# Seven products that nobody reads in each batch of the first layer's attention

## The chip, the cores and the metric

The kernel runs on one core of one Trainium2 chip. The metric is the device time of one execution in microseconds; of several runs the median counts. Times inside a run are counted from the start of the profiled span.

## What is computed

Two transformer layers over x (8 batches, 100 tokens, 256 features), each an attention over a context and a feed-forward part with a residual; the change touches only the first layer's attention:

```python
x = x + _L0_xattn_ref(_layernorm(x), ctx_512, Wq, Wkv_expand, Wout)
# inside: 16 heads of 16 features, causal mask, so that of the
# 1444 context rows only the first 100 are ever attended to
scores = einsum('bhqd,bhkd->bhqk', qh, kh) * inv_sqrt_d
attn = softmax(where(causal, scores, min))
out = einsum('bhqk,bhkd->bhqd', attn, vh).reshape(b, sq, H) @ Wout.T
```

Behind it come a mixture of 8 experts with top-1 routing and a shared expert, then in the second layer a latent attention over all 1444 context rows with rotary tables, and a quantised feed-forward part.

## The kernel before, in words

Every engine has its own written-out program, and semaphores join them. PE (TensorE) is the engine that the change touches. All operands of this part are float32, and a float32 product shows in the trace as two MATMUL and two LDWEIGHTS instructions; a transpose shows as one.

The first layer's attention is a pipeline over the 8 batches, in steps (`for step in range(B + 3)`, L840). Batch 0's scores are taken earlier (L768), then PE turns and multiplies weights for the second layer (L783 to L812). In one step PE does, in this order:

- the scores of batch b = step (`scores0`, L757 to L764): four groups g of four heads; the four products of a group use 32 rows of the array each (K = 32) and write 100 columns each into banks 0 to 3. The last one signals `s0_done`. DVE waits for it (L1673), adds the mask (L1677), takes the maximum (L1681), and ACT computes 16 exponentials (L1387);
- for batch step - 1, whose exponentials are done (`s0_exp`, L852): 16 transposes of the weights of attention (L861) in two halves, between which ACT copies the first half (L1351);
- four products (`qb_head`, L834) that fold weights for the second layer, into banks 0 to 3; ACT and DVE copy their results (L1351, L1715, L1716);
- the transposes of the earlier batches' output and normalised rows (L873, L882), and the router's logits (L825) into bank 6 from column 400;
- the values (L890): 16 products, one for each head, with a stationary operand of 100 columns and a moving one of 17, into columns 0 to 271 of bank 6. The last signals `pv0_done`, on which DVE divides by the sums (L1721, L1722);
- the output projection (L900) of the batch before into bank 7; on its signal DVE adds the residual (L1699), takes the statistics (L1701 to L1703), POOL the power (L605), and DVE normalises the rows (L1709) that L882 turns. On DVE, L1709 stands behind the mask and maximum of the next batch.

`mm` is the matmul of TensorE, `ident` a 128x128 identity in float32, `HT` is 400, `S` 100, `HG` and `NG` 4, `HD` 16.

Of the kernel before, what the change touches and what calls it, by code (L numbers as in the profile page):

```python
# [47 lines left out]
HT = T // 2  # L48
# [84 lines left out]
def l0_place(h):  # L133

    return HG * (h % 8 // 2) + 2 * (h // 8) + h % 2
# [7 lines left out]
def build(nc, x, ctx_in, wq0, wkv0, wout0, router, gate_up, down, sh_gate, sh_up, sh_down,  # L143
          wq1, kcq, kckv, wqr, wkr, wo1, fg, fu, fd, lnw, rope_q, rope_kc, rope_ks, out):
    with ExitStack() as ctx:
# [15 lines left out]
        def place(name, shape, dt=F32):  # L161
            at = cursor[0]
            cursor[0] += size_of(shape, dt)
            assert cursor[0] <= total, (name, cursor[0])
            return nc.alloc_sbuf_tensor_at(name, shape, dt, offset=slab_at + at)
# [3 lines left out]
        ident = place("ident", [128, 128])  # L169
# [170 lines left out]
        ps = ctx.enter_context(nc.psum_tensor("ps", [128, 8, 512], F32))  # L340
# [347 lines left out]
        def _(pe):  # L688
            mm, turn = nc.tensor.matmul, nc.tensor.transpose
# [9 lines left out]
            for n, src in ((0, wq_n), (2, wout_n)):  # L699
                if n == 2:  # L700
                    o = job_bank(1)
                    for r in range(4):
                        last = turn(o[0:CD, 128 * r:128 * r + 128], wkv_n[:, r, :], ident[:, :])
                    last.then_inc(w_turned, 1)
                o = job_bank(n)
                for c in range(DC):
                    for r in range(DC):
                        last = turn(o[:, (DC * c + r) * 128:(DC * c + r + 1) * 128],
                                    src[:, r, 128 * c:128 * c + 128], ident[:, :])
                last.then_inc(w_turned, 1)  # L710
            pe.wait_ge(ld_ctx0, 16)
            for n in (3, 4):
                o = job_bank(n)
                for j in range(4):
                    last = turn(o[0:CD, S * j:S * j + S], ctx0[:, 4 * (n - 3) + j, :], ident[0:S, 0:S])
# [3 lines left out]
            for c in range(DC):  # L719
                last = turn(o[:, NE * c:NE * c + NE], router_n[:, 128 * c:128 * c + 128], ident[0:NE, 0:NE])  # L720
            last.then_inc(w_turned, 1)
            for j in range(4):
                pe.wait_ge(xn_ready, 2 * j + 2)
                o = job_bank(6 + j)
                for c in range(DC):
                    for i in range(2):
                        last = turn(o[:, (2 * c + i) * S:(2 * c + i + 1) * S],
                                    xn[:, 2 * j + i, 128 * c:128 * c + 128], ident[0:S, 0:S])
# [10 lines left out]
            for n in range(2):  # L739
                pe.wait_ge(w_kept, 8 + 2 * n)  # L740
                for g in range(NG // 2):
# [4 lines left out]
                    for c in range(DC):  # L746
                        last = mm(o[:, 0:HT], wqT[:, c, 128 * g:128 * g + 128], xnT[:, c, HT * n:HT * n + HT],
                                  start=c == 0, stop=c == DC - 1)
# [5 lines left out]
                job += 1  # L754


            def scores0(b):  # L757

                tok = slice(S * b, S * b + S)
                for g in range(NG):  # L760
                    for i in range(HG):
                        p = slice(HS * i, HS * i + HS)
                        last = mm(ps[0:S, i, S * g:S * g + S], qT[p, g, tok], kT[p, g // 2, tok], start=True, stop=True)
                last.then_inc(s0_done, 1)  # L764

            pe.wait_ge(proj_kept_a, 8)
            pe.wait_ge(proj_kept_v, 8)
            scores0(0)  # L768
            pe.wait_ge(ld_st1, 48)
            pe.wait_ge(w_kept, 10)  # L770
            for j in range(NH // 2):
                last = turn(ps[:, 4, CD * j:CD * j + CD], wkr_n[:, 2 * j:2 * j + 2, :].rearrange("d h r -> d (h r)"), ident[0:CD, 0:CD])
# [49 lines left out]
            def logits(b):  # L822

                for c in range(DC):
                    last = mm(ps[0:S, 6, LG_AT + NE * b:LG_AT + NE * b + NE], xnT[:, c, S * b:S * b + S], routerT[:, c, :],  # L825
                              start=c == 0, stop=c == DC - 1)
                return last

            def qb_head(h):

                if h == 0:
                    pe.wait_ge(ld_st2, 32)
                for c in range(DC):
                    last = mm(ps[:, h % 4, QB * c:QB * c + QB], wq1_n[:, h, 128 * c:128 * c + 128], kcq_n[:, h, :],  # L834
                              start=True, stop=True)
                last.then_inc(qb_product, 1)
# [3 lines left out]
            for step in range(B + 3):  # L840
                if 1 <= step < B:

                    b = step
                    pe.wait_ge(s0_masked, b)
                    if b >= 2:
                        pe.wait_ge(qb_kept_a, b - 1)
                        pe.wait_ge(qb_kept_v, b - 1)
                    scores0(b)
                if 1 <= step <= B:

                    b = step - 1
                    pe.wait_ge(s0_exp, b + 1)  # L852
                    if b >= 2:
                        pe.wait_ge(o0_kept, b - 1)
                    if b >= 3:
                        pe.wait_ge(xn2_kept, b - 2)
                    for half in range(2):
                        if half:
                            pe.wait_ge(p0_kept, 2 * b + 1)
                        for j in range(8):  # L860
                            last = turn(ps[0:S, 4 + j // 4, S * (j % 4):S * (j % 4) + S],  # L861
                                        sm[b % 2][:, 8 * half + j, :], ident[0:S, 0:S])
                        last.then_inc(p0_turned, 1)
                    pe.wait_ge(s0_masked, min(step + 1, B))
                    qb_head(2 * b)
                    qb_head(2 * b + 1)
                    pe.wait_ge(p0_kept, 2 * b + 2)
                if 2 <= step <= B + 1:

                    b = step - 2  # L870
                    pe.wait_ge(ao_ready, b + 1)
                    for c in range(DC):
                        last = turn(ps[:, 4, S * c:S * c + S], ao[:, 128 * c:128 * c + 128], ident[0:S, 0:S])  # L873
                    last.then_inc(o0_turned, 1)
                if step >= 3:

                    b = step - 3
                    pe.wait_ge(xn2_ready, b + 1)
                    if b:
                        pe.wait_ge(xn2_kept, b)  # L880
                    for c in range(DC):
                        last = turn(ps[:, 5, S * c:S * c + S], xn[:, b, 128 * c:128 * c + 128], ident[0:S, 0:S])  # L882
                    last.then_inc(xn2_turned, 1)
                if 1 <= step <= B:

                    b = step - 1
                    if b >= 3:
                        logits(b - 3)
                    for h in range(NH):
                        last = mm(ps[0:S, 6, (HD + 1) * h:(HD + 1) * h + HD + 1], pT[:, l0_place(h), :], vaug[:, b, h, 0:HD + 1],  # L890
                                  start=True, stop=True)
                    last.then_inc(pv0_done, 1)
                if 2 <= step <= B + 1:

                    b = step - 2
                    pe.wait_ge(o0_kept, b + 1)
                    if b:
                        pe.wait_ge(x1_ready, b)
                    for c in range(DC):
                        last = mm(ps[0:S, 7, 0:D], oT[:, c, :], woutT[:, c, :], start=c == 0, stop=c == DC - 1)  # L900
                    last.then_inc(out0_done, 1)
# [3 lines left out]
            for b in range(B - 3, B):  # L905
                last = logits(b)
# [19 lines left out]
            for k in range(2 * FM):  # L926
                n, m = k // FM, k % FM
                if k >= 2:
                    pe.wait_ge(hs_ready, k - 1)
                for a, done in ((0, sg_done), (1, su_done)):  # L930
                    for c in range(DC):
                        last = mm(ps[:, 2 * (k % 2) + a, 0:HT], sgu[:, c, a, 128 * m:128 * m + 128],
                                  xnT[:, c, HT * n:HT * n + HT], start=c == 0, stop=c == DC - 1)
# [320 lines left out]
            for b in range(B):  # L1254
                for s in range(SLOTS):
                    k, u, at = SLOTS * b + s, PAIRS * b + s // LANE, s % LANE
# [844 lines left out]
```

## Time and profile before

| | us |
|---|---|
| runs | 1000.01, 1003.54, 989.32 |
| median | 1000.01 |
| profiled execution, its time | 991.17 |
| its span | 989.4 |
| mean granted clock of TensorE, share of full speed | 0.911 |
| PE busy in the span | 872.1 |
| DVE, ACT, POOL busy | 579.7, 416.8, 445.8 |

The span runs from the first to the last instruction. Busy times of engines overlap, so they don't add up to the span; what counts is which engine the others wait for in a stage. The granted clock is 1.00 at 2.4 GHz and 0.50 at 1.2 GHz.

### The profile page before, as it was taken

How to read it: one execution, taken by the hardware profiler on the slowest of the kernel's cores; microseconds unless marked ns; L12 is line 12 of the kernel's file. 1: busy time of each engine (PE TensorE's matmuls, PEld its weight loads, DVE VectorE, ACT ScalarE, POOL GpSimd, SP SyncE). 2: the span in 40 equal slices, each digit the busy share in tenths (PEclk: the TensorE clock that was granted, in tenths of full speed). 3: DMA queues.
4: the chain of work that ended last, by engine and by line, in shares of the span. 5: the costliest groups of instructions: out<-in, count | busy, mean ns of one | idle time of the engine just before them, and what ended most of it. 6: DMA issues, size and time to landing. Idle time of an engine off the chain costs nothing.

```text
span 989.4 us, 15479 instructions
## 1 busy us (share of the span) xinstructions
PE 872.1 (88%) x5812; PEld 654.9 (66%) x5812; DVE 579.7 (59%) x1104; ACT 416.8 (42%) x896; POOL 445.8 (45%) x464
## 2 busy tenths in 40 slices
PE   5959997998898779999898998988988989889884
PEld 3738776687897557777676676766766767665542
DVE  3433552422237556757668658749758857866535
ACT  2335564121212235454553453464454455355531
POOL 2000000460005027876765765756757675556540
PEclk9775777898999779999998999999999999999977
DMA  9252002468941000000000000000000000000000
GB/s 216 85 177 79 1 1 60 162 228 295 337 139 34 17 16 1 10 25 1 10 25 1 9 21 10 9 20 10 5 25 10 1 14 10 1 10 13 4 10 9
DMA packets 42167, 52.26 MB, mean 53 GB/s; under 512 B 12231, under 2 KB 35705, under 8 KB 41837
## 3 DMA queue, kind: packets, MB, share of 16 engines
q1 hardware_dynamic: 41068, 49.63, 16.2%
q0 software_dynamic: 1024, 1.64, 0.6%
q8 instruction: 46, 0.75, 0.3%
q14 instruction: 29, 0.23, 0.1%
HBM read 45.80 MB, written 5.36 MB: 52 GB/s over the span
## 4 chain that ended last, share of the span: by engine, by line
PE 66%; DVE 16%; DMA 6%; ACT 5%; issue 5%; POOL 1%; SPq 1%; POOLq 0%; ACTq 0%; DVEq 0%
PE ps L1130 12%; PE ps L1142 9%; PE ps L1110 7%; PE ps L1054 5%; PE ps L978 4%; PE ps L1165 3%; PE ps L890 3%; DVE nm L1856 3%; PE ps L1081 2%; PE ps L991 2%; PE ps L1059 2%; DMA xs<-xs_scratch 2%; DVE h L1917 2%; DMA kcq_n<-in_L_xattn_w_kc_q_dram 1%; PE ps L900 1%
## 5 line engine op out<-in xcount | busy, mean ns | idle before, releaser
L583 POOL TENSOR_TENSOR acc<-acc,pt 120x800 f32<-120x800 f32 (+1 forms) x157 | 300.5, 1914 | 123.4 <-ACT pt L1578 91.4
L1578 ACT ACTIVATE pt<-ps 120x400 f32<-120x400 f32 (+1 forms) x384 | 189.6, 504 | 237.7 <-PE ps L1130 230.4
L1856 DVE TENSOR_REDUCE nm<-ps 128x1 f32<-128x482 f32 (+1 forms) x336 | 214.6, 653 | 103.0 <-PE ps L1110 100.2
L1130 PE MATMUL ps<-qh,khl 128*120 128x400 f32 (+1 forms) x384 | 168.2, 438 | 24.8 <-ACT pt L1578 23.4
L1110 PE MATMUL ps<-khl,qh 128*128 128x482 f32 (+1 forms) x336 | 136.0, 409 | 10.3 <-DVE nm L1856 9.6
L1142 PE MATMUL ps<-pt,kv 120*64 120x400 f32 (+1 forms) x768 | 144.8, 513 | 0.0
L1130 PE MATMUL ps<-ql,kh 65*120 65x400 f32 (+1 forms) x384 | 137.1, 357 | 0.0
L1130 PEld LDWEIGHTS ps<-qh,khl 128*120 128x120 f32 (+1 forms) x384 | 73.1, 190 | 71.8 <-ACT pt L1578 34.7
L605 POOL TENSOR_TENSOR rstd<-veps,mhalf 100x1 f32<-100x1 f32 (+2 forms) x19 | 13.0, 683 | 201.9 <-DVE veps L1703 150.8
L1142 PEld LDWEIGHTS ps<-pt,kv 120*64 120x64 f32 (+1 forms) x768 | 52.9, 139 | 66.4 <-issue 58.0
L1054 PEld LDWEIGHTS ps<-x3T,wqb 128*128 128x128 f32 x512 | 76.6, 195 | 6.8 <-DVE xyz L1827 1.7
L1054 PE MATMUL ps<-x3T,wqb 128*128 128x100 f32 x512 | 75.0, 274 | 2.7 <-ACT x3T L1351 1.4
L1130 PEld LDWEIGHTS ps<-ql,kh 65*120 65x120 f32 (+1 forms) x384 | 73.9, 192 | 4.3
L1110 PEld LDWEIGHTS ps<-khl,qh 128*128 128x128 f32 (+1 forms) x336 | 61.6, 184 | 21.6 <-DVE nm L1856 18.8
L583 POOL TENSOR_TENSOR acc<-pt,pt 121x800 f32<-121x800 f32 x16 | 30.5, 1904 | 95.0 <-ACT pt L1578 95.0
L978 PE MATMUL ps<-xsT,egu 128*128 128x128 f32 x448 | 53.3, 278 | 0.8 <-ACT xsT L1351 0.8
L978 PEld LDWEIGHTS ps<-xsT,egu 128*128 128x128 f32 x448 | 52.6, 194 | 1.7 <-ACT xsT L1351 1.2
L1165 PE MATMUL ps<-bmat,ct 128*100 128x256 f32 x128 | 36.3, 410 | 15.4 <-DVE ct L1877 14.8
L1837 DVE TENSOR_TENSOR ql<-ps,qh 64x400 fp32r<-64x400 f32 x32 | 18.2, 569 | 49.1 <-ACT qh L1498 48.9
L1827 DVE TENSOR_TENSOR xyz<-ps,ropeq 64x200 f32<-64x200 f32 x128 | 46.2, 361 | 1.3
L657 POOL DMA_INDIRECT xn<-ys_scratch,slot x8 | 8.2, 1026 | 82.5 <-DMA ys_scratch<-ysb 80.5
L1498 ACT ACTIVATE qh<-ps 64x400 fp32r<-64x400 f32 x64 | 31.9, 499 | 31.1 <-PE ps L1081 30.5
(269 smaller groups left out, 1319.9 us busy)
## 6 DMA issues: line engine op xcount, KB each, us to landing
egu<-_L_ffn_gate_up_proj_dram SPq DMA_DIRECT2D x14, 1024.0 KB, 5.4
edn<-in_L_ffn_down_proj_dram SPq DMA_DIRECT2D x14, 512.0 KB, 6.5
spread<-inv_scratch SPq DMA_DIRECT2D x30, 100.0 KB, 2.7
craw<-in_ctx_dram SPq DMA_DIRECT2D x8, 360.0 KB
wo_n<-in_L_xattn_Wo_dram SPq DMA_DIRECT2D x1, 2048.0 KB, 10.7
wq_n<-in_L_xattn_Wq_dram SPq DMA_DIRECT2D x1, 2048.0 KB, 9.7
xs_scratch<-zero SPq DMA_DIRECT2D x1, 1792.0 KB, 12.8
xs<-xs_scratch SPq DMA_DIRECT2D x14, 128.0 KB, 5.8
```

The source lines that it names most:

```text
L583: nc.gpsimd.tensor_tensor(total[r, :, :], before[r, :, :], pt[j % PT_BUF][r, :, :], ALU.add).then_inc(p_added, 1)
L890: last = mm(ps[0:S, 6, (HD + 1) * h:(HD + 1) * h + HD + 1], pT[:, l0_place(h), :], vaug[:, b, h, 0:HD + 1], start=True, stop=True)
L978: last = mm(ps[:, 2 * (t % 2) + a, TR * m:TR * m + TR], egu[t % EBUF][:, c, FI * a + 128 * m:FI * a + 128 * m + 128], xsT[t % 2][:, c, :], ...
L1054: mm(ps[:, 6, S * part:S * part + S], wqb[:, c, h, 0:128], x3T[:, c, :], start=c == 0, stop=c == DC - 1)
L1110: mm(ps[0:w, 3 + m % 2, 0:MN], qh[u % 2][:, 128 * i:128 * i + w], khl[b % 2][:, MSTART[n]:MSTART[n] + MN], start=True, stop=True).then_inc ...
L1130: last = mm(ps[0:key_rows(t), k % 2, 0:HT], lhs[:, keys], rhs[:, HT * a:HT * a + HT], start=first, stop=not first)
L1142: last = mm(ps[CD * a:CD * a + CD, 2, 0:HT], kv[b % KV_BUF][r, t, :], pt[j % PT_BUF][r, a, :], start=t == 0, stop=t == KT - 1)
L1165: last = mm(ps[0:S, 6, 0:D], ct[:, S * i:S * i + S], bmat[:, i, :], start=i == 0, stop=i == GH - 1)
L1498: last = nc.scalar.activation(qh[u % 2][p:p + CD, HT * a:HT * a + HT], ps[CD * a:CD * a + CD, 5, 0:HT], ACT.Copy)
L1578: nc.scalar.activation(pt[j % PT_BUF][0:rows, k % 2, :], ps[0:rows, k % 2, 0:HT], ACT.Exp).then_inc(p_ready, 1)
L1827: last = tt(o[CD * j:CD * j + CD, 2, e:HG:2, :], ps[CD * e:CD * e + CD, 7, 0:HT // 2].rearrange("p (i q) -> p i q", i=HG // 2), ropeq[CD * ...
L1856: nc.vector.tensor_reduce(nm3[0:w, i, n:n + 1], ps[0:w, 3 + m % 2, 0:MN], AX.X, ALU.max).then_inc(m_reduced, 1)
```

## The change

A helper `keep_warm(bank, at, n)` issues n products of the identity with its own first 112 columns into columns `at` to `at + 111` of a bank. It is called once after each of the score groups 1, 2 and 3 of the batches 1 to 7 (bank 1, 2 or 3, from column 400), and in the values of every batch ahead of the heads 2, 6, 10 and 14 (bank 6, from column 276). At the end of the scores of the batches 1 to 7 stands one more product, of one column with one column, which now carries the signal `s0_done`. Nothing reads these results.

```diff
--- before.py
+++ after.py
@@ -754,6 +754,11 @@
                 job += 1
 
 
+            def keep_warm(bank, at, n):
+
+                for _ in range(n):
+                    mm(ps[:, bank, at:at + 112], ident[:, :], ident[:, 0:112], start=True, stop=True)
+
             def scores0(b):
 
                 tok = slice(S * b, S * b + S)
@@ -761,6 +766,10 @@
                     for i in range(HG):
                         p = slice(HS * i, HS * i + HS)
                         last = mm(ps[0:S, i, S * g:S * g + S], qT[p, g, tok], kT[p, g // 2, tok], start=True, stop=True)
+                    if b and g:
+                        keep_warm(g, HT, 1)
+                if b:
+                    last = mm(ps[0:1, 0, HT:HT + 1], ident[:, 0:1], ident[:, 0:1], start=True, stop=True)
                 last.then_inc(s0_done, 1)
 
             pe.wait_ge(proj_kept_a, 8)
@@ -887,6 +896,8 @@
                     if b >= 3:
                         logits(b - 3)
                     for h in range(NH):
+                        if h % 4 == 2:
+                            keep_warm(6, 276, 1)
                         last = mm(ps[0:S, 6, (HD + 1) * h:(HD + 1) * h + HD + 1], pT[:, l0_place(h), :], vaug[:, b, h, 0:HD + 1],
                                   start=True, stop=True)
                     last.then_inc(pv0_done, 1)
```

## Rows read from the trace of the kernel before

**Rows 1.** The page: busy time, and TensorE's granted clock in 40 slices.

```profile
PE 872.1 (88%) x5812; PEld 654.9 (66%) x5812; DVE 579.7 (59%) x1104; ACT 416.8 (42%) x896; POOL 445.8 (45%) x464
...
PEclk9775777898999779999998999999999999999977
```

**Rows 2.** Chain of waits, 74 to 170 us: start, length, what, instructions.

```profile
77.67 5.19 PE ps L890 x32
...
131.77 1.83 DVE sm L1677
...
135.66 0.33 DVE xn L1709
...
136.03 0.39 PE ps L882 x2
...
136.70 3.74 PE ps L890 x32
140.44 1.85 PE ps L900 x4
142.28 1.60 PE ps L763 x32
...
159.09 2.83 PE ps L890 x32
161.92 1.39 PE ps L900 x4
```

**Rows 3.** Stretches: length, busy us (instructions) by engine, granted clock, DMA.

```profile
76.90:90.50 13.60, 12.61 (x90) 12.04 (x89) 5.12 (x7) 6.59 (x21) 0.00 (x0) 0.50 0.22 70
90.60:94.00 3.40, 3.40 (x38) 3.34 (x38) 0.72 (x3) 2.86 (x11) 0.00 (x0) 1.00 0.03 5
94.10:97.40 3.30, 3.30 (x39) 2.28 (x38) 1.96 (x7) 1.67 (x7) 0.54 (x1) 0.50 0.00 0
...
131.60:138.30 6.70, 5.58 (x56) 5.14 (x53) 4.66 (x6) 4.29 (x12) 0.46 (x1) 1.00 0.01 4
138.40:145.20 6.80, 6.80 (x57) 5.51 (x56) 3.12 (x7) 2.69 (x11) 0.54 (x1) 0.50 0.00 0
...
152.10:155.40 3.30, 3.16 (x12) 1.86 (x11) 1.84 (x6) 1.58 (x7) 0.24 (x1) 0.50 0.00 0
```

**Rows 4.** Timeline of PE: start, length, line, output<-inputs, shape, count.

```profile
131.63 0.89 PE L861 MATMUL ps<-ident,sm 100*100 100x100 f32 x8
...
143.82 1.54 PE L861 MATMUL ps<-ident,sm 100*100 100x100 f32 x8
```

**Rows 5.** Timeline of PE, wide stationary operands at either clock.

```profile
310.76 2.03 PE L1054 MATMUL ps<-x3T,wqb 128*128 128x100 f32 x16 [1.42 <-ACT x3T L1351]
312.62 1.06 PE L1059 MATMUL ps<-x3T,wqt 128*128 128x100 f32 x8
...
338.57 3.57 PE L1054 MATMUL ps<-x3T,wqb 128*128 128x100 f32 x16
341.93 1.43 PE L1059 MATMUL ps<-x3T,wqt 128*128 128x100 f32 x6
```

**Rows 6.** Stretches of the rows 5 and 7: granted clock behind POOL's.

```profile
34.10:35.10 1.00, 0.92 (x33) 0.85 (x33) 0.00 (x0) 0.00 (x0) 0.00 (x0) 1.00 0.00 0
310.70:312.60 1.90, 1.84 (x16) 1.84 (x17) 1.71 (x6) 0.00 (x1) 0.58 (x1) 1.00 0.04 9
338.60:341.90 3.30, 3.30 (x17) 3.30 (x16) 1.28 (x3) 0.00 (x0) 0.00 (x0) 0.50 0.00 0
```

**Rows 7.** Timeline of PE, the first score pass.

```profile
34.19 0.96 PE L763 MATMUL ps<-kT,qT 32*100 32x100 f32 x32 [0.61 <-DVE vaug L1669]
```

**Rows 8.** Timeline of PE, a product of one column.

```profile
207.97 0.28 PE L953 MATMUL ps<-wcol,ones 128*128 128x1 f32 x2
```

**Rows 9.** Timeline of ACT, the exponentials of two batches.

```profile
125.47 4.39 ACT L1387 ACTIVATE sm<-sm,mx 100x100 f32<-100x100 f32 x16
...
136.69 4.40 ACT L1387 ACTIVATE sm<-sm,mx 100x100 f32<-100x100 f32 x16
```

## The prediction

> **What bounds the kernel now.** The page comes first: PE is busy for 88% of the span, and the row of its granted clock dips in the third to the seventh of the 40 slices [rows 1]. The chain of waits then says whose time that is. In the first layer's attention it runs almost wholly through PE: values (L890), output projection (L900), scores (L763), and between them transposes and the folded weight products. In the batch shown another engine holds it only from 131.77, when DVE's mask and maximum start from the score pass, to the normalised rows (L1709) for which PE waits at L882 [rows 2]. So a microsecond added to PE in this stage is nearly a microsecond of the kernel.
>
> The view by stretches gives the clock. PE runs at 1.2 GHz (0.50) from 76.9 to 90.5, then alternates: six stretches at 1.2 GHz, four of 3.3 us and two of 6.8 (the first, the last and one long one are shown), 26.8 us with PE busy in 26.7, each followed by one at 2.4 GHz, of which the one from 131.6 is shown [rows 3]. Matched with the order of work: the clock falls during a value pass (138.4 lies in the one from 136.70) or behind one, and it comes back after output projection and scores (131.6, where the transposes begin) [rows 2, 4]. A value pass is 32 instructions of only 17 moving columns each, since every f32 product is issued as two instructions (16 heads, x32). That is the place where the change puts four wide products; the other three go among the scores.
>
> **The change, part by part.** It adds work and removes, moves or makes wait nothing. Value products: four per batch, eight batches, 32. Score products: one after each of the groups 1 to 3, for batches 1 to 7, 21. Together 53 products of a 128-column stationary operand with 112 moving columns. Then seven products of one column, which carry the signal to DVE. There are no DMAs and no new semaphore waits. The places written (columns 400 to 511 of banks 1 to 3, 276 to 387 of bank 6) are read by nobody.
>
> *One wide product.* The nearest row is L1054: stationary 128 columns, moving 100. At 2.4 GHz, 16 instructions start over 312.62 - 310.76 = 1.86 us, 0.116 us each; at 1.2 GHz over 341.93 - 338.57 = 3.36 us, 0.21 each [rows 5, 6]. A product is two instructions: 0.23 us, or 0.42 at the low clock. The four value products make one value pass longer by 0.93 us on its 2.83 [rows 2].
>
> *The stall in the scores.* The score products use 32 rows each, four at a time: 32 instructions in 0.96 us at 2.4 GHz [rows 6, 7]. A product over all 128 rows between two such groups must let one drain. The traces show no such border. Bounds: nothing, or the exposed tail of the L1054 block (2.03 busy less 1.86), 0.17 us; nothing excludes either. I take 0.1 for each of 21, 2.1 us; twice that at the low clock.
>
> *The one-column product.* Nearest: L953, two instructions of one moving column, 0.28 us with latency [rows 8]. Bounds 0 and 0.28; I take 0.1, so 0.7 us for seven.
>
> *Sum at the high clock:* 53 x 0.232 = 12.3, + 2.1 + 0.7 = 15.1; the four of batch 0 stand in the 1.2 GHz stretch before 90.5 and cost 4 x 0.19 = 0.8 more: **15.9 us**. All of it is on PE's path. DVE starts its mask later by the score products (0.7 to 1 us), and queued behind it are the maximum, the normalisation for L882 and the copies of L834's results; but PE's own next work starts as much later, so the wait ahead of L882 (136.03) stays as it is. ACT's exponentials have slack: they end at 129.86 and 141.09 [rows 9], and the transposes that need them start at 131.63 and 143.82 [rows 4]. A faster PE would have these 1.8 to 2.7 us to use, and the added products give them back.
>
> *What the clock can return.* If all six low stretches went, their 26.8 us would at best be halved, 13.4. The score pass falls only from 1.60 to 0.96 us [rows 2, 7], not by half, so I take **12.5 us**. Batch 0 could get its clock earlier as well: between 0 and half of one 3.3 us stretch, 1.7 us, taken at 0.8.
>
> *A rule that speaks against it.* The clock fell at 94.0 behind 3.40 us in which PE was busy for all of them [rows 3]. The Trainium skill (TensorE: Matmul & The Clock Gate, section "Why this matters for your kernels") advises to avoid idle gaps between bursts of products; the added products fill no gap, so by that rule alone they would not change the clock, which is the second rival below. With gaps as the only cause the fall at 94.0 does not agree.
>
> *Both ends.* Clock held throughout: 15.9 - 12.5 = +3.4 us. Clock pattern as now: of the 32 value products eight stand at 1.2 GHz (batch 0's four, and two in each of the two passes into which a low stretch reaches, as in that of 3.74 us) [rows 2], 24 x 0.23 + 8 x 0.42 = 8.9; all 21 score products do, 8.8; stalls 4.2; one-column products 1.4. Total +23.3 us. The trace does not show where between these it falls: the value pass becomes richer in streaming than the one ahead of every fall, but remains poorer than the transposes and weight products over which the clock held from 131.6 on [rows 3, 4]. I take the middle, falls in about every second batch: (3.4 + 23.3)/2 - 0.8 = **+12.5 us**.
>
> The profiled execution took 991.17 us (span 989.4), low among the runs (989.32, 1000.01, 1003.54; mean 997.6, median 1000.01). On its own time the sum gives 1003.7, on the median 1012.5; I forecast **1008 us**, between them. A change of under 2%, 20 us, can hardly be told from none with runs this far apart.
>
> **The rivals.**
> 1. *Clock held throughout, nothing more.* For it: the added products stand in exactly the passes ahead of each fall. Against it: they are 0.93 us in a pass of 2.83 + 0.93. +3.4 us: 995 on the profiled execution, 1003 on the median.
> 2. *The products don't do what they are there for:* the pattern stays as it is. For it: falls follow busy passes, and scores and transposes at the low clock did not raise it before 90.5 either [rows 3]. +23.3 us: 1014 to 1023. This is also the case of slower by over 2%, together with a clock that falls more often because the batches are longer.
> 3. *Faster.* The clock must rise by the end of batch 0's value pass (77.67 + 5.19 = 82.86) [rows 2], which would save up to 3 of the some 6 busy us before 90.5, and hold through the output projection at 161.92 (half of its 1.39 us, 0.7), with stalls and one-column products costing nothing. Then 13.4 + 3 + 0.7 = 17.1 against 12.3 + 0.8 = 13.1: -4.0 us, 987 on the profiled execution, 996 on the median. It decides only where no fall is left; each one kept costs about (23.3 - 3.4)/6 = 3.3 us. Against it: the low stretch before 90.5 lasted through passes of every kind.
> 4. *Loads don't overlap.* The Trainium skill (the same page, Part 3, "The mechanism") has weight loads overlap running products only for other rows of the array. By it a wide product over all rows would pay load and stream one after the other; taking its 107 ns for 128 columns and the stream's 93, an estimate from that page, 0.4 us a product and about 21 us for 53. The trace prices the same load under a 100-column stream at 0.116 us an instruction [rows 5], so load and stream did overlap there. I give it no case of its own; it would end in the band of rival 2.
>
> **How the numbers follow.** Forecast 0.48; rival 1 0.20; rival 2 0.22; rival 3 0.10. The forecast's band is 1000 to 1016; the range reaches down into rival 1 and part of 3 and up over most of rival 2: 994 to 1023. Faster by over 2% would need -20 us, more than the whole low-clock time can return: 0.02. Slower by over 2% is the upper half of rival 2 and a little of the forecast: 0.14. Within 2%: 0.84.
>
> **What would show it.** L890 and L763 each get a second group with "ident,ident" (or the line of the helper): 106 instructions of 112 columns, 14 of one. Their spacing should be 0.116 at 2.4 and 0.21 at 1.2 GHz. The stage, 76.9 to 163.3 before, should end at about 176 (161.92 + 1.39 and 12.5); rival 1 ends it near 167, rival 2 near 187, rival 3 near 159. The stretches at 1.2 GHz between 90.5 and the stage's end should be three or four instead of six. Scores at 2.4 GHz would show the stall directly: a pass of four groups should be 0.96 + 3 x 0.33 + 0.1 = 2.05 us. Wrong would be: a wide product that costs over 0.3 us at the high clock; a later stage that moves by more than the first one; or an ACT wait at the transposes, which would mean that exponentials, not PE, became the bound.

## The result, and the profile after

| | median, us | runs, from to | profiled execution |
|---|---|---|---|
| before | 993.23 | 10, 981.74 to 1008.65 | 991.17 |
| after | 1029.31 | 10, 1006.35 to 1035.25 | 1016.2 |

The change makes the kernel slower: the ratio is 1.0248, 95% interval 1.0155 to 1.034, and the two profiled executions differ by 25.0 us. The medians of all ten runs differ by 36 us. The ratio takes only runs within 1.5% of their kernel's fastest, which of the change's twelve with a clock on record leaves four, 1006 to 1020 us at a mean granted clock of 0.906 to 0.912, the profiled one among them, and drops eight, 1027 to 1035 us at 0.887 to 0.891. Where ratio and medians disagree below, both are given. The forecast was 1008 us in a range of 994 to 1023. The direction was right, but the loss is larger than forecast. The four runs of 1006 to 1020 us lie inside the range, the other eight and the median of 1029 outside it.

The page of the kernel after, its busy time and its granted clock [rows 1]:

```profile
PE 898.5 (89%) x5932; PEld 677.8 (67%) x5932; DVE 580.2 (57%) x1104; ACT 417.3 (41%) x896; POOL 445.8 (44%) x464
...
PEclk9876958699899969999998999999999999999977
```

PE has 120 instructions and 26.4 us more. DVE and ACT are unchanged. The stage is the time from the first value product to the end of the last output projection but one. Before it is 85.84 us, after it is 108.21. The first view has, behind the length, busy us (instructions) of PE, PE's weight loads, DVE, ACT and POOL, the second PE's alone; then both have granted clock, DMA share, GB/s:

```profile
77.46:163.30 85.84, 78.66 (x693) 69.03 (x691) 42.25 (x80) 48.49 (x152) 3.25 (x6) 0.76 0.07 21
```

```profile
78.19:186.40 108.21, 101.11 (x805) 0.75 0.08 21
95.40:122.50 27.10, 24.94 (x260) 1.00 0.00 1
122.60:149.80 27.20, 26.21 (x158) 0.50 0.00 1
...
153.30:156.60 3.30, 3.30 (x14) 0.50 0.01 2
156.70:166.90 10.20, 9.21 (x104) 1.00 0.01 2
167.00:170.30 3.30, 3.30 (x15) 0.50 0.00 0
```

22.4 of the 25.0 us are in this stage. The mean clock hardly moved, 0.76 to 0.75, but its pattern did. There is now one stretch of 27 us at 2.4 GHz, which covers two whole batches, where the longest one in the stage before was 6.9 us, and behind it one of 27 us at 1.2 GHz. From the mean clock, (1 - 0.75) x 2 x 108.2 = 54 us of the stage are at the low clock, against 41 before.

The timeline shows both kinds of added product at 2.4 GHz. The columns are start, length, line, shapes and count; times from start to start are what each occupies. First the values, then a score pass, then a score pass at 1.2 GHz:

```profile
96.21 0.45 PE L760 MATMUL ps<-ident 128*128 128x112 f32 x2
96.50 0.80 PE L901 MATMUL ps<-vaug,pT 100*100 100x17 f32 x8
97.15 0.45 PE L760 MATMUL ps<-ident 128*128 128x112 f32 x2
...
100.63 0.61 PE L768 MATMUL ps<-kT,qT 32*100 32x100 f32 x16
101.17 0.47 PE L760 MATMUL ps<-ident 128*128 128x112 f32 x2
101.57 0.43 PE L768 MATMUL ps<-kT,qT 32*100 32x100 f32 x8
...
103.11 0.19 PE L772 MATMUL ps<-ident 128*1 128x1 f32 x2
103.23 0.89 PE L870 MATMUL ps<-ident,sm 100*100 100x100 f32 x8
...
126.83 1.00 PE L768 MATMUL ps<-kT,qT 32*100 32x100 f32 x16
127.77 0.77 PE L760 MATMUL ps<-ident 128*128 128x112 f32 x2
...
131.19 0.57 PE L870 MATMUL ps<-ident,sm 100*100 100x100 f32 x2
```

A product with the eight value instructions behind it takes 97.15 - 96.21 = 0.94 us. Eight value instructions alone are 2.83/4 = 0.71 [rows 2], so the product costs 0.23 us, as forecast. At 1.2 GHz it costs more. These are batch 0's values, first before and then after:

```profile
77.46 5.40 PE L890 MATMUL ps<-vaug,pT 100*100 100x17 f32 x32
82.79 1.67 PE L763 MATMUL ps<-kT,qT 32*100 32x100 f32 x32
```

```profile
78.77 0.75 PE L760 MATMUL ps<-ident 128*128 128x112 f32 x2
79.31 1.40 PE L901 MATMUL ps<-vaug,pT 100*100 100x17 f32 x8
80.55 0.75 PE L760 MATMUL ps<-ident 128*128 128x112 f32 x2
```

The product with its eight takes 80.55 - 78.77 = 1.78 us, eight alone (82.79 - 77.46)/4 = 1.33, so it costs 0.45 us. The score pass takes 103.23 - 100.63 = 2.60 us, where the first score pass of the kernel before took 0.96 [rows 7], and 0.89 from its start to that of the next instructions (34.19 to 35.08). At 1.2 GHz it takes 131.19 - 126.83 = 4.36 instead of 1.60. One product among the scores thus costs (2.60 - 0.89 - 0.12)/3 = 0.53 us, more than twice one among the values.

Summed over the stage from start to start: the six score passes take 19.9 us instead of 9.5, the eight value passes 38.0 instead of 27.1. That is 10.4 and 10.9, 21.3 of the 22.4 us. The other 1.1 are a balance: the seven output projections take 9.6 us instead of 12.5, as more of them ran at 2.4 GHz, and the rest 4.0 more. So 18 of the 21 products among the scores, with six one-column products, cost about as much as the 32 among the values, each at the clock that it met.

### The profile page after: what moved, and what is told of

It is laid out like the page before. It is cut to its first block, busy times and chain, and to the rows that moved or that the text cites. A ratio compares the mean times of both kernels' runs of the same rounds, so it can differ in the third digit from the quotient of the medians.

```text
span 1014.4 us, 15719 instructions
## 1 busy us (share of the span) xinstructions
PE 898.5 (89%) x5932; PEld 677.8 (67%) x5932; DVE 580.2 (57%) x1104; ACT 417.3 (41%) x896; POOL 445.8 (44%) x464
## 4 chain that ended last, share of the span: by engine, by line
PE 67%; DVE 16%; DMA 6%; ACT 5%; issue 4%; POOL 1%; SPq 0%; POOLq 0%; ACTq 0%; DVEq 0%
PE ps L1141 12%; PE ps L1153 9%; PE ps L1121 6%; PE ps L1065 5%; PE ps L989 4%; PE ps L1176 3%; PE ps L1092 3%; DVE nm L1867 3%; PE ps L901 3%; PE ps L1002 2%; PE ps L1070 2%; PE ps L760 2%; DMA xs<-xs_scratch 2%; DVE h L1928 2%; DMA kcq_n<-in_L_xattn_w_kc_q_dram 1%
## 5 line engine op out<-in xcount | busy, mean ns | idle before, releaser
L583 POOL TENSOR_TENSOR acc<-acc,pt 120x800 f32<-120x800 f32 (+1 forms) x157 | 300.5, 1914 | 126.2 <-ACT pt L1589 94.3
L1121 PEld LDWEIGHTS ps<-khl,qh 128*128 128x128 f32 (+1 forms) x336 | 61.5, 183 | 22.4 <-DVE nm L1867 19.1
L1176 PE MATMUL ps<-bmat,ct 128*100 128x256 f32 x128 | 38.6, 431 | 15.5 <-DVE ct L1888 14.8
L657 POOL DMA_INDIRECT xn<-ys_scratch,slot x8 | 8.2, 1027 | 80.9 <-DMA ys_scratch<-ysb 78.9
## 6 DMA issues: line engine op xcount, KB each, us to landing
wo_n<-in_L_xattn_Wo_dram SPq DMA_DIRECT2D x1, 2048.0 KB, 10.4
```

What stands on the lines that cost most here:

```text
L583: nc.gpsimd.tensor_tensor(total[r, :, :], before[r, :, :], pt[j % PT_BUF][r, :, :], ALU.add).then_inc(p_added, 1)
L1121: mm(ps[0:w, 3 + m % 2, 0:MN], qh[u % 2][:, 128 * i:128 * i + w], khl[b % 2][:, MSTART[n]:MSTART[n] + MN], start=True, stop=True).then_inc ...
L1176: last = mm(ps[0:S, 6, 0:D], ct[:, S * i:S * i + S], bmat[:, i, :], start=i == 0, stop=i == GH - 1)
```

## The experiments

**Two theories.** Theory A: the products among the scores do the harm, through their borders with the 32-row products and because the clock then doesn't come back after output projection and scores. Theory B: any added product costs its time and lengthens the low stretches alike. Each run's stage is one row of the view by stretches, for PE; they stand together in a table at the end of this part, with the clocks of whole executions, and rows on which a verdict rests stand in fences.

**1. The values alone.** The loop of the scores as before:

```diff
-                    if b and g:
-                        keep_warm(g, HT, 1)
-                if b:
-                    last = mm(ps[0:1, 0, HT:HT + 1], ident[:, 0:1], ident[:, 0:1], start=True, stop=True)
```

> The change with the four value products of each batch alone; no products among the scores, no one-column product. Theory A (the products among the scores do the harm: each costs 0.53 us at 2.4 GHz and 0.87 at 1.2, and they keep the clock from coming back after the output projection and scores): the score pass is 1.6 or 0.96 us again, no stretch at 1.2 GHz behind 95 us is longer than 7 us, the stage from the first value product to the end of the last output projection but one (85.8 us before, 108.2 after) takes 86 to 94 us, and the time is within 1% of the kernel before. Theory B (any added product lengthens the low stretches alike): a stretch of over 10 us at 1.2 GHz behind 95 us, stage 97 us or more, 1.2% or more slower.

Measured: 1000.41 us against 1001.23 before, ratio 1.0064 (0.9969 to 1.0159). The stage is 96.6 us, over what theory A gave (86 to 94) and just under what B gave; the score pass is 0.89 us again, from start to start. One low stretch behind 95 us is 10.2 us long, which A had excluded. The time is within A's 1%, though its interval reaches B's 1.2%; the stage fits neither. The mean clock of whole executions was higher than before, 0.917 against 0.900 (medians of four and seven).

**2. The scores alone.**

```diff
-                        if h % 4 == 2:
-                            keep_warm(6, 276, 1)
```

> The change with the three score products of each batch and the one-column product alone; no value products. Theory A: score passes of 2.6 us at 2.4 and 4.4 at 1.2 GHz, stage 98 to 106 us, 1.3% to 2.2% slower than before. Theory B: half of the change's loss or less, for 21 of 53 products: stage up to 96 us, up to 1.1% slower.

Measured: 1016.88 us against 1001.23, ratio 1.0234 (1.0144 to 1.0325), nearly the whole loss of the change. In its trace:

```profile
81.20:199.20 118.00, 111.09 (x741) 0.59 0.06 16
72.10:116.40 44.30, 35.92 (x210) 0.50 0.29 92
```

44.3 us pass at 1.2 GHz without a break, across an output projection (from 102.99) and the score pass of 4.36 us behind it (104.92 to 109.28). Nine of them lie ahead of the stage, where the clock was low before the change as well [rows 3]. A second stretch lies wholly inside the stage:

```profile
119.90:150.50 30.60, 28.63 (x173) 0.50 0.00 1
```

It covers two score passes (from 120.58 and from 139.98). Before, the clock had come back behind each such pair, as at 131.6 [rows 3]. Both effects that theory A names are there, and larger than it said: the stage is over its 98 to 106 us, the loss over its 2.2%. Theory B's bounds (96 us, 1.1%) are passed by far. The trace is of the longest of four executions; the median clock of all four was 0.892 against 0.900 before.

**3. Products of the scores behind the fourth group,** all three together:

```diff
-                    if b and g:
-                        keep_warm(g, HT, 1)
                 if b:
+                    for g in range(1, NG):
+                        keep_warm(g, HT, 1)
```

> The whole change, but the three score products stand together behind the fourth group. If the cost beside the two instructions is a stall at each border between products of 32 rows and of 128, only one border is left of five: the pass takes about 2.0 us at 2.4 GHz instead of 2.60, and 3.3 instead of 4.36 at 1.2; 4 to 7 us less than with the change. If the 128-row products are slow by themselves here, the pass stays at 2.6.

Measured: 1000.63 against 1001.23, ratio 1.0038 (0.9934 to 1.0143). The same 53 products, the same arithmetic, and the loss is gone:

```profile
119.07 0.96 PE L768 MATMUL ps<-kT,qT 32*100 32x100 f32 x32
119.96 0.92 PE L760 MATMUL ps<-ident 128*128 128x112 f32 x6
120.81 0.19 PE L772 MATMUL ps<-ident 128*1 128x1 f32 x2
120.93 0.81 PE L870 MATMUL ps<-ident,sm 100*100 100x100 f32 x7
```

```profile
94.95 1.67 PE L768 MATMUL ps<-kT,qT 32*100 32x100 f32 x32
...
98.23 1.16 PE L870 MATMUL ps<-ident,sm 100*100 100x100 f32 x8
```

The pass is 120.93 - 119.07 = 1.86 us instead of 2.60, and 98.23 - 94.95 = 3.28 instead of 4.36 at 1.2 GHz. A pass before has two changes between 32-row and whole-array products, at its ends; the change makes them six, this kernel two. So (2.60 - 1.86)/4 = 0.19 us for each at 2.4 GHz and 1.08/4 = 0.27 at 1.2. This kernel gained 14 us of stage over the change (94.3 against 108.2), of which the borders are 6 x 0.74 to 6 x 1.08, 4 to 6 us; the rest is clock: 0.84 instead of 0.75 in these traces. Whole executions agree, with a median clock of 0.919 against 0.890 for the change.

**4. The same products, narrow.**

```diff
-                    mm(ps[:, bank, at:at + 112], ident[:, :], ident[:, 0:112], start=True, stop=True)
+                    mm(ps[:, bank, at:at + 8], ident[:, :], ident[:, 0:8], start=True, stop=True)
```

> The whole change with 8 moving columns instead of 112 in the 53 products. The load of 128 columns should still set their time, 0.23 us a product at 2.4 GHz. If the wide stream holds the clock in the value passes, the clock now falls in every value pass as before, no stretch at 2.4 GHz behind 95 us is longer than 7 us (27.3 in the change's trace), and the kernel is 0 to 1% slower than the change. If the stream does nothing for the clock, the stretches look as in the change's trace and the time is the same.

Measured: 1030.77 against 1001.23, ratio 1.0354 (1.0262 to 1.0447). That interval overlaps the change's, and the change's own median is 1029.31.

```profile
78.23:199.20 120.97, 114.06 (x804) 0.61 0.07 20
```

A narrow product costs nearly as much PE time (127.23 to 127.45, 0.22 us, and 0.93 with its eight values). In this trace the clock is 0.61 instead of 0.75: in every batch one stretch of 3.4 us at 2.4 GHz and 10 to 14 us at 1.2. But this trace is of the longest of four executions, and the change's is of one of the four below 1020 us. Over whole executions the median clock is 0.888 here and 0.890 for the change. So it is not shown that the 112 streamed columns help the clock. What differs is that none of the four executions here reached the 0.906 to 0.912 that four of the change's twelve had (0.896 at most), and four are too few to say that the narrow kernel never does. By the Trainium skill's advice to avoid idle gaps (TensorE: Matmul & The Clock Gate, "Why this matters for your kernels") the two kernels would run alike, as neither adds a gap. The medians do not speak against that; the two traces do (94 us at the low clock against 54), each for one execution.

**5. The border without a wide product.** On the kernel before:

```diff
+                    if b and g:
+                        last = mm(ps[0:1, g, HT:HT + 1], ident[:, 0:1], ident[:, 0:1], start=True, stop=True)
```

> The kernel before with a product of one column (128 rows, one stationary and one moving column) behind each of the score groups 1 to 3 of the batches 1 to 7: the borders between 32-row and 128-row products without a wide product. If the border itself is the stall (about 0.30 us at 2.4 and 0.40 at 1.2 GHz), a score pass takes 0.96 + 3 x 0.35 = 2.0 us, 2.8 to 3.2 at the low clock, and the kernel is 8 to 12 us slower than before. If the stall comes from loading 128 columns, the pass takes up to 1.4 us (2.0 at the low clock) and the kernel is at most 4 us slower.

Measured: 994.81 against 996.76, ratio 1.0086 (1.0024 to 1.0148). The medians say a little faster, the ratio a little slower, so the time decides between the two expectations no better than the pass below does.

```profile
105.27 0.61 PE L763 MATMUL ps<-kT,qT 32*100 32x100 f32 x16
105.81 0.19 PE L765 MATMUL ps<-ident 128*1 128x1 f32 x2
105.93 0.43 PE L763 MATMUL ps<-kT,qT 32*100 32x100 f32 x8
...
106.89 0.29 PE L863 MATMUL ps<-ident,sm 100*100 100x100 f32 x1
```

The pass is 106.89 - 105.27 = 1.62 us, between the two expectations (2.0 and 1.4). Against 0.89 that is 0.73 for three one-column products and four more borders: 0.18 us a border if all of it is put down to them. If a one-column product itself takes the 0.12 us that it took in the change, 0.09 are left. So part of the stall is there without a wide load; whether all 0.19 us are is not shown.

The clock did not suffer. Its median over ten executions was 0.912, against 0.905 in nineteen of before, and the trace holds 2.4 GHz for 51 us, with nothing added to the value passes:

```profile
96.50:147.50 51.00, 44.93 (x499) 1.00 0.01 1
```

So borders alone do not keep the clock low, and one long stretch at 2.4 GHz in one trace is no proof that added products hold it.

**6. No border: the added products in 32 rows too.**

```diff
                     if b and g:
-                        keep_warm(g, HT, 1)
-                if b:
-                    last = mm(ps[0:1, 0, HT:HT + 1], ident[:, 0:1], ident[:, 0:1], start=True, stop=True)
+                        for i in range(HG):
+                            p = slice(HS * i, HS * i + HS)
+                            last = mm(ps[0:S, i, HT:HT + 112], qT[p, g, tok], ident[p, 0:112], start=True, stop=True)
```

> The whole change, but each of the products among the scores is made as four products of 32 rows (stationary the group's queries, 112 columns of the identity moving), like the scores themselves, and the one-column product is left out: as much streaming, no border. If the border is the stall, a group more costs 0.22 to 0.25 us at 2.4 GHz: the score pass takes 1.6 to 1.7 us instead of 2.60 (2.8 to 3.0 instead of 4.36 at 1.2), and the kernel loses 0 to 1% against before instead of 2.5%. If added products in the score pass cost more by themselves, the pass stays over 2.3 us and the loss over 1.8%.

Measured: 997.41 against 996.22 (medians; there is no ratio). The pass runs from 96.56 to 98.03, 1.47 us:

```profile
96.56 0.61 PE L768 MATMUL ps<-kT,qT 32*100 32x100 f32 x16
96.99 0.37 PE L772 MATMUL ps<-ident,qT 32*100 32x112 f32 x8
97.19 0.35 PE L768 MATMUL ps<-kT,qT 32*100 32x100 f32 x8
...
98.03 0.38 PE L870 MATMUL ps<-ident,sm 100*100 100x100 f32 x2
```

An added group takes about 0.2 us, against 0.53 for the product over 128 rows, and in its trace the clock holds for 40.7 us without a fall (87.80:128.50). Experiments 3 and 6 thus agree that the stall goes when the border goes; 5 shows about half of it or more without the wide product.

**7, 8. Real work in the value pass, nothing added.** On the kernel before, the output projection's two products, with their waits, ahead of heads 6 and 11:

```diff
                     for h in range(NH):
+                        if step >= 2 and h in (6, 11):
+                            c = (6, 11).index(h)
...
+                            o = mm(ps[0:S, 7, 0:D], oT[:, c, :], woutT[:, c, :], start=c == 0, stop=c == DC - 1)
```

> The kernel before, nothing added: the two products of the output projection stand inside the value pass, ahead of heads 6 and 11, instead of behind it. If the clock falls because the value pass streams little, real work in it holds the clock as well as the added products and costs nothing: fewer us at 1.2 GHz than 26.8 behind 90 us, stage from 85.8 down to 76 to 82 us, kernel 0.4% to 1% faster than before. If the mean over a batch is what counts, the stretches and the time are as before.

Measured: 1001.03 against 996.76, ratio 1.0121 (1.0048 to 1.0194), though the medians differ by 0.4% only: somewhat slower, and both expectations missed. The traced execution is the shortest of ten, and still has a low stretch of more than a whole batch:

```profile
84.90:108.70 23.80, 21.82 (x154) 0.50 0.00 1
```

A reason could be that with the projection spread out nothing dense is left that would bring the clock back once it is down; no run tests that. With a weight product in the value pass as well (ahead of value 3):

```diff
                     qb_head(2 * b)
-                    qb_head(2 * b + 1)
                     pe.wait_ge(p0_kept, 2 * b + 2)
...
+                        if h == 3:
+                            qb_head(2 * b + 1)
```

> As out_in, and the second of the two folded weight products pairs (L834, the head 2b+1) stands ahead of value 3. It leaves 0.66 us less between the transposes and the wait for ACT's second copy, so PE waits up to 0.3 us a batch, 2.4 us. If streaming inside the value pass holds the clock, no low stretch is left behind the first batch and the stage is 76 to 80 us; if the thinner first half (transposes) now lets it fall, the stage is 86 us or more.

Measured: 1013.53 against 996.76 in four runs, without a ratio; stage 110.1 us, clock 0.56, as the second expectation said (86 us or more). Three of the four took over 1012 us and one 992.35, so the direction is likely and the size open.

**9 to 12. Denser and cheaper products.** The values alone, with bf16 operands and 256 moving columns in one instruction, written to bank 7; four of them a batch, then eight (twice), then eight in four pairs. The helper's line against the change's, and the condition for eight:

```diff
-                    mm(ps[:, bank, at:at + 112], ident[:, :], ident[:, 0:112], start=True, stop=True)
+                    mm(ps[:, 7, 256:512], ident_bf[:, :], ident_bf[:, :].unsqueeze(1).to_broadcast([128, 2, 128]), start=True, stop=True)
...
-                        if h % 4 == 2:
+                        if h % 2 == 0:
```

> Values only, and each of the four products of a batch in bf16, 128 columns stationary and 256 moving, one instruction of about 0.11 us instead of two of 0.116: 0.43 us a value pass for nearly half the streaming. If the clock pays for streaming, it falls somewhat less often than before and the kernel is level with before or up to 0.7% faster; if the low stretches stay as before, it is 0.3% slower (32 x 0.11 = 3.5 us).

> As v_bf with eight bf16 products in each value pass, 0.86 us, the price of the change's four at 2.4 GHz with 0.85 us of streaming instead of 0.75. If streaming in the value pass holds the clock, under 17 us at 1.2 GHz are left behind the first batch, a stage of 88 to 92 us and level with before within 0.7%; if it does not, 7 to 10 us (0.7% to 1%) slower.

> The kernel with eight bf16 products in each value pass once more, against before in five rounds, since its first runs were 0.8% below before by the medians with an interval that still took in no change. If the gain is real, the median is 0.4% to 1.2% below before and the clock again holds at 2.4 GHz for more than 30 us behind batch 0; if it was luck of the clock's phase, level with before and stretches at 1.2 GHz of over 17 us in all.

> The same eight bf16 products a value pass, in four pairs at the four places of the change. If their amount holds the clock: as v_bf8, 0.4% to 1.2% faster than before. If the even spacing matters: low stretches as in v_only, level with before or slower.

```profile
109.94 0.27 PE L760 MATMUL ps<-ident_bf 128*128 128x256 bf16 x1
110.05 0.45 PE L897 MATMUL ps<-vaug,pT 100*100 100x17 f32 x4
110.34 0.27 PE L760 MATMUL ps<-ident_bf 128*128 128x256 bf16 x1
```

```profile
74.72:154.40 79.68, 70.42 (x755) 0.90 0.10 28
90.20:158.40 68.20, 57.46 (x659) 1.00 0.09 23
```

Four: 992.71 against 996.22, ratio 1.0067 (1.0018 to 1.0115), stage 93.6. Eight: 988.23 against 996.22, ratio 0.9971 (0.9901 to 1.0042), and again 985.41 against 997.21, ratio 0.9993 (0.9932 to 1.0055). Pairs: 990.24 against 997.21, ratio 1.0012 (0.9938 to 1.0086), stage 82.7, clock 0.89. A bf16 product takes 110.05 - 109.94 = 0.11 us. In the first trace of eight the clock rises once and holds for 68.2 us (24 and 44 us, with 3.4 low between, in the second), and a batch takes 115.07 - 104.73 = 10.3 us. The stage is 79.7 us, and 79.9 in the second trace: 6 us less than before, though eight products were added, and below the 88 to 92 us expected. The kernel with four was expected level or up to 0.7% faster if the clock pays, 0.3% slower if not; its median is 0.35% lower, its ratio 0.7% higher, so it decides nothing. Over all 22 runs of this kernel the mean is 986.9 us against 995.7 and 997.1 for the runs of before beside them, 0.9% to 1% less; the ratio shows no difference. The clock is higher: medians of 0.924 and 0.927 against 0.903 and 0.902. It is level or better; a gain clear of 2% it is not. Whether even spacing helps stays open: the pairs lie between in time, and their clock is 0.923.

| kernel | stage, us | clock in it | low, us | this execution, us (median of all) | clock of whole executions, median (before beside it) |
|---|---|---|---|---|---|
| before | 85.8 | 0.76 | 41 | 991.2 (993.2) | 0.900 to 0.905 |
| after | 108.2 | 0.75 | 54 | 1016.2 (1029.3) | 0.890 |
| 1 values alone | 96.6 | 0.75 | 48 | 996.6 (1000.4) | 0.917 (0.900) |
| 2 scores alone | 118.0 | 0.59 | 97 | 1023.7 (1016.9) | 0.892 (0.900) |
| 3 scores' products at the end | 94.3 | 0.84 | 30 | 999.3 (1000.6) | 0.919 (0.900) |
| 4 narrow | 121.0 | 0.61 | 94 | 1033.8 (1030.8) | 0.888 (0.900) |
| 5 one-column borders | 86.6 | 0.82 | 31 | 983.3 (994.8) | 0.912 (0.905) |
| 6 in 32 rows | 88.4 | 0.89 | 19 | 994.9 (997.4) | 0.921 (0.903) |
| 7 projection in the values | 95.1 | 0.64 | 68 | 992.1 (1001.0) | 0.902 (0.905) |
| 8 and a weight product | 110.1 | 0.56 | 97 | 1014.4 (1013.5) | 0.888 (0.905) |
| 9 four bf16 | 93.6 | 0.70 | 56 | 1002.3 (992.7) | 0.909 (0.903) |
| 10 eight bf16 | 79.7 | 0.90 | 16 | 977.7 (988.2) | 0.924 (0.903) |
| 11 eight again | 79.9 | 0.90 | 16 | 975.9 (985.4) | 0.927 (0.902) |
| 12 in pairs | 82.7 | 0.89 | 18 | 989.1 (990.2) | 0.923 (0.902) |

The fourth column is (1 - clock) x 2 x stage. In 7 and 8 the last five values stand behind the projection that ends the stage and are not in it. Each row's first three numbers are of one execution, and executions of one kernel differ by 20 to 30 us, so for the clock I go by the last column. Where trace and median point apart, as in 5 and 9, I trust the median for the time and the trace for the pass.

The change's own trace explains 25 of the 36 us between the medians. Its eight executions of 1027 to 1035 us had a clock of about 0.889 against the traced one's 0.907, which is some 37 us more at 1.2 GHz (0.018 x 2 x 1030, an estimate). No trace of them was kept, so where these lie is not shown.

## Why the prediction was right or wrong

**What bounds the stage:** right. 22.4 of 25.0 us of the loss stand in it, and PE's time went through nearly whole; ACT's exponentials did not become the bound. The other 11 us between the medians are in no kept trace.

**The wide product,** 0.232 us: right for the 32 among the values (0.23 at 2.4 GHz, 0.45 at 1.2 where the sum had 0.42).

**The stall in the scores:** this step failed. The prediction took 0.1 us a product with 0.17 as its upper bound, and a pass of 2.05 us. The pass measured 2.60. Less 0.12 for the one-column product, each product cost 0.53 instead of 0.33, so its stall was 0.30, outside the bound. The bound came from a block of equal products, which has no border in it. Three products make four more changes of rows a pass, each 0.19 us at 2.4 GHz and 0.27 at 1.2 (experiment 3; 6 has no such stall, and 5 has 0.09 to 0.18 with one column). The Trainium skill states this as a rule (TensorEngine Tiling (Array Packing), section "Tiling Modes", "Key Properties"): to change the tiling mode drains the engine. The passes of 2.60 and 1.86 us agree with it, and it would have spoken for the upper end. Seven passes at these prices are 5 to 8 us where the sum had 2 to 4.

**The clock:** this step failed too. The middle was taken, with falls in every second batch and 12.5 us in all. (A small slip inside it: the score pass at 2.4 GHz was put at 0.96 us, which counts the end of its last instruction; from start to start it is 0.89.) Part of the forecast happened, the stretch of 27 us at 2.4 GHz, but its opposite happened as well. The prediction saw only that wide products in a thin pass may hold the clock. It did not ask what the products among the scores do while the clock is low. There they stretch from 1.60 to 4.36 us the very pass behind which it had come back, and it stayed low for 27 us. Experiment 2 shows long low stretches with the score products alone (44.3 and 30.6 us), and experiments 3 and 6 a higher clock than before without the borders (0.919 and 0.921). It is not the border alone, as experiment 5 kept it and its clock was 0.912. So it took products that load 128 columns and borders together; with 8 columns streamed instead of 112 (experiment 4) the clock was as low, 0.888. Why the clock does not come back behind such a pass stays open.

**Rival 2** priced the pattern as now at +23.3 us; the stage shows +22.4. The number fits by luck, as the composition doesn't: its 8.9 us for the values are 10.9, its 14.4 for scores, stalls and one-column products (12.3 for the six passes in the stage) are 10.4, and the pattern is not the old one. **Rival 1** did not happen in the change; a clock that holds behind batch 0 was seen in the trace of experiment 10, a different kernel. **Rival 3** did not happen. **Rival 4**, loads that don't overlap (the Trainium skill, TensorE: Matmul & The Clock Gate, Part 3, "The mechanism"), has 0.4 us a product with the stream's 93 ns, which are 112 columns at 1.2 GHz. At that clock the values show 0.45, so there it is not refuted. At 2.4 GHz, with the stream halved, the same sum gives 0.31, an estimate from that page, and the values show 0.23: there load and stream overlap in part at least. The 0.53 among the scores is mostly the border's, since the same products one behind the other at the pass's end take 0.85/3 = 0.28 each.

**The signs to watch for** named a pass of 2.05 us, a stage that ends at 176 and three or four low stretches. There were 2.60, 186.4, and behind 95 us three whole ones and the start of a fourth at 184, of which the first was eight times as long as the usual 3.4.

## What to carry to other kernels

Put filler products, if any, only between products of the same row mode. Cheap ones that stream much did best here: as bf16 with 256 moving columns a product cost 0.11 us against 0.23, and eight of them a pass raised the clock at no loss of time, while no filler here gained 2%. Price such a change twice, for the clock high and for the clock low, and count every border that it makes. An execution whose clock alternates gives runs 20 to 30 us apart, so neither a verdict of one per cent nor one on the clock rests on one trace: compare the clocks of all runs.

## What the runs showed of the hardware

A change between 32-row and 128-row products cost 0.19 us at 2.4 GHz and 0.27 at 1.2 beside wide products, and 0.09 to 0.18 at 2.4 GHz beside products of one column. A product that loads 128 columns and streams 8 took as long as one that streams 112 (0.22 and 0.23 us). The clock fell behind 3.40 us in which PE was busy for all of them (at 94.0 [rows 3]) and came back behind 3.30 us of the same kind (the change, 153.3 to 156.6). Executions of one kernel differed in mean clock by up to 0.050 (experiment 10, 0.895 to 0.945). Spreading dense work evenly, without adding any, made the kernel somewhat slower (ratio 1.0121), and one trace of it stayed low for 23.8 us at a time.
